# Moving the last 16 units of a pooling loop into the attention stage behind it

### What is the reference?

```python
def _L0_tok_ref(x, W, b, chunk_size):          # x (8, 8192, 128), chunk_size 16
    xr = x.reshape(Bq, n, chunk_size, Dq)
    logits = jnp.einsum('bncd,ed->bnce', xr, W) + b
    attn = jax.nn.softmax(logits, axis=-2)
    return jnp.sum(xr * attn, axis=-2)
...
h = _L0_tok_ref(x, ...)
h = h + _L0_attn_ref(_layernorm(h, axis=-1), ...)
h = h + _L0_ffn_ref(_layernorm(h, axis=-1), ...)
```

### Which lines change?

The loop pools 28 super-tiles. The other four (the 512 rows of the last batch) are 16 units spread over 22 turns of a new stage 0, with places in SEQUENCE of their own. They use the four banks that the attention steps use later: one for transposes, three for logits. Their buffers lie in tiles that are not yet in use. Attention's step (3, "a") of batch 0 waits for the last pooled rows on PE and ACT. The times in the list are set anew for all steps. The last four pairs of lags below are those of PE, ACT, POOL and DVE, in that order.

```diff
+SUPERS = B * S // SUPER
+EARLY = SUPERS - 4
...
-    NSUPER = B * S // SUPER
+    NSUPER = EARLY
...
+            for n in range(2):
+                sp.wait_ge(transposed, (EARLY + n - 1) * UNITS)
+                sp.dma_start(mem["x_late"][:, n], x_v[EARLY + n]).then_inc(loaded[n], 16)
...
-START = [0.0, 40.4, 79.8, 119.9, 159.7, 199.8, 239.1, 279.8]
+TURNS = [8.03, 11.62, 12.69, 15.27, 17.07, 19.83, 20.47, 21.28, 23.86, 24.71, 25.87, 28.59, 29.93, 32.59, 34.81,
+         35.30, 38.17, 43.93, 47.20, 51.56, 58.65, 61.06]
+START = [0.0, 40.1, 79.3, 119.6, 159.0, 198.9, 238.0, 278.6]
...
+    (1, "a"): 8.66, (1, "n"): 12.78, (1, "r"): 16.24, (1, "m"): 18.56, (1, "c"): 40.49, (2, "a0"): 51.71,
+    (2, "a1"): 52.87, (2, "z"): 56.66, (2, "r0"): 59.88, (2, "a2"): 61.79, (2, "a3"): 62.72, (2, "a4"): 64.57,
...
+SEQUENCE = sorted([(START[b] + at, b, stage, step) for b in range(B) for (stage, step), at in STEPS.items()]
+                  + [(at, turn, 0, "p") for turn, at in enumerate(TURNS)])
...
+    l_psX, l_psL = bank(0), [bank(n) for n in range(1, 4)]
...
+        def late_transposes(u):
+            n, k = u // UNITS, u % UNITS
+            pe.wait_ge(l_loaded[n % 2], 16 * (n // 2 + 1))
+            pe.wait_ge(copied, u)
+            for a in range(A):
+                mm = nc.tensor.transpose(l_psX[:, a * P:(a + 1) * P], l_xin[:, n % 2, k, a * D:(a + 1) * D],
+                                         ident[:, :])
+            mm.then_inc(transposed, 1)
+
+        def late_project(u):
+            pe.wait_ge(copied, u + 1)
+            pe.wait_ge(exped_l, u - 2)
+            nc.tensor.matmul(l_psL[u % 3], mem["tok_wT"][:, :], l_xT[u % 6], start=True, stop=True)\
+              .then_inc(projected, 1)
...
+        def s0p(turn, q):
+            for lag, step in ((3, late_subtract), (1, late_project), (0, late_transposes)):
...
+            for lag, step in ((2, late_bias), (3, late_exp), (0, late_copy)):
...
+            for lag, step in ((4, late_weigh), (6, late_scale)):
...
+            for lag, step in ((3, late_subtract), (5, late_sums), (1, late_max), (5, late_invert)):
...
         def s3a(b, q):
+            late_done(pe, b)
```

More of the change, by code:

```diff
@@ L49, in need @@
         eng.wait_ge(semaphore, value)
+SUPER, UNITS = 2048, 4
+A, GU = 4, 32
+SUPERS = B * S // SUPER
+EARLY = SUPERS - 4
 def pool_chunks(nc, mem, sem, x_dram, later, later_loaded):
-    SUPER, UNITS = 2048, 4
-    NSUPER = B * S // SUPER
-    A, GU = 4, 32
+    NSUPER = EARLY
     hT, ident, par, wT = mem["hT"], mem["ident"], mem["par"], mem["tok_wT"]
@@ L96, in pool_chunks @@
         ON_PE = (0, 2, 3)
+        sems = dict(loaded=loaded, transposed=transposed, copied=copied, logits=logits, maxed=maxed, biased=biased,
+                    subtracted=subtracted, subtracted_pe=subtracted_pe, exped=exped, weighted=weighted,
+                    esummed=esummed, wsummed=wsummed, ehalved=ehalved, inverted=inverted, pooled=pooled)
         def counted(units, u, v):
@@ L270, in _ @@
             pipeline(dve, 7, ((6, sums), (1, maximum), (3, subtract), (7, invert)))
+    return sems | dict(x_v=x_v)
 TILES = N // P
@@ L483, in begun @@
     return sum(PLACE_OF[(c, *other)] < PLACE_OF[(b, *me)] for c in range(B))
-START = [0.0, 40.4, 79.8, 119.9, 159.7, 199.8, 239.1, 279.8]
+LATE = (SUPERS - EARLY) * UNITS
+TURNS = [8.03, 11.62, 12.69, 15.27, 17.07, 19.83, 20.47, 21.28, 23.86, 24.71, 25.87, 28.59, 29.93, 32.59, 34.81,
+         35.30, 38.17, 43.93, 47.20, 51.56, 58.65, 61.06]
+START = [0.0, 40.1, 79.3, 119.6, 159.0, 198.9, 238.0, 278.6]
 STEPS = {
[12 rows of a table removed]
-}
-SEQUENCE = sorted((START[b] + at, b, stage, step) for b in range(B) for (stage, step), at in STEPS.items())
[12 rows of a table added]
+}
+SEQUENCE = sorted([(START[b] + at, b, stage, step) for b in range(B) for (stage, step), at in STEPS.items()]
+                  + [(at, turn, 0, "p") for turn, at in enumerate(TURNS)])
 PLACE_OF = {(b, stage, step): n for n, (_, b, stage, step) in enumerate(SEQUENCE)}
@@ L579, in attend_and_route, with slots_of, flat @@
     sg, hs = sb("r_silu", [P, NS, T]), sb("r_hidden", [P, NS, T])
+    def slots_of(*tiles):
+        return [t[:, n * 512:(n + 1) * 512] for t in tiles for n in range(t.shape[1] // 512)]
+    def flat(t, dims):
+        return t.rearrange(f"p {dims} -> p ({dims})")
+    l_xin = mem["x_late"]
+    l_xT = slots_of(flat(sg[:, :, :], "s t"), flat(hs[:, :, :], "s t"), flat(gT[:, :, :], "f t"))
+    l_ex = slots_of(flat(rows[:, :, :, :], "q j n"), flat(mem["e_rows"][:, :, :, :], "q j n"))
+    l_xe = slots_of(mem["wide"][4], xfT[:, :])
+    l_eh = [flat(t[:, :, :], "j e").rearrange("p (g c) -> p g c", g=GU) for t in (lg, rep, pos)]
+    l_shift = oc
+    l_minus = carve(P)
+    l_mx, l_mb = carve(2, GU), carve(4, GU)
+    l_esum, l_wsum, l_rec = carve(2, UNITS, GU), carve(2, UNITS, GU), carve(2, UNITS, GU)
     def ps(name, n=1):
@@ L692, in attend_and_route, with counted, wait_subtracted, late @@
         nc, mem, sem, ctx, xs, psR, psT, ring[0], (ring_used, 10 * B))
+    pool_sems = mem["pool"]
+    l_loaded, transposed, copied, maxed, biased = (pool_sems[n] for n in ("loaded", "transposed", "copied", "maxed",
+                                                                          "biased"))
+    projected, exped_l, weighted, esummed, wsummed = (pool_sems[n] for n in ("logits", "exped", "weighted", "esummed",
+                                                                             "wsummed"))
+    ehalved, inverted, pooled = (pool_sems[n] for n in ("ehalved", "inverted", "pooled"))
+    l_subtracted, l_subtracted_pe = pool_sems["subtracted"], pool_sems["subtracted_pe"]
+    minus_made = sem("l_minus_made")
+    FIRST, UPTO = EARLY * UNITS, SUPERS * UNITS
+    ON_PE = (0, 2, 3)
+    IN_HALVES = (0, 1, 2)
+    l_psX, l_psL = bank(0), [bank(n) for n in range(1, 4)]
+    b_tok = pc("tok_b")
+    def counted(units, u):
+        k = u % UNITS
+        return (u - k) * len(units) + UNITS * sum(w <= k for w in units)
+    def wait_subtracted(eng, u):
+        if u % UNITS in ON_PE:
+            eng.wait_ge(l_subtracted_pe, counted(ON_PE, u))
+        else:
+            eng.wait_ge(l_subtracted, counted((1,), u))
+    def late(turn, lag):
+        u = FIRST + turn - lag
+        return u if FIRST <= u < UPTO else None
+    def late_done(eng, b):
+        if b == 0:
+            eng.wait_ge(pooled, UPTO)
     def sent(b):
@@ L698, in on_sp @@
     def on_sp(sp):
+        for n in range(EARLY + 2, SUPERS):
+            sp.wait_ge(transposed, (n - 1) * UNITS)
+            sp.dma_start(l_xin[:, n % 2], pool_sems["x_v"][n]).then_inc(l_loaded[n % 2], 16)
         plan_sp_first(sp)
@@ L709, in on_pe, with late_subtract @@
     def on_pe(pe):
+        def late_transposes(u):
[11 more added lines that the diff above has]
+              .then_inc(projected, 1)
+        def late_subtract(u):
+            if u % UNITS not in ON_PE:
+                return
+            pe.wait_ge(minus_made, 1)
+            pe.wait_ge(biased, u + 1)
+            nc.tensor.matmul(l_psL[u % 3].rearrange("d (g c) -> d g c", g=GU), l_minus,
+                             l_mb[:, u % 4, :].unsqueeze(2).to_broadcast([P, GU, CHUNK]), start=False, stop=True,
+                             skip_group_check=True).then_inc(l_subtracted_pe, UNITS)
+        def s0p(turn, q):
+            for lag, step in ((3, late_subtract), (1, late_project), (0, late_transposes)):
+                u = late(turn, lag)
+                if u is not None:
+                    step(u)
         def s1a(b, q):
@@ L867, in s4t @@
             mm.then_inc(shared_mm, 1)
-        batch_pipeline(pe, {1: {"a": s1a, "c": s1c}, 2: {"a": s2a, "t": s2t},
+        batch_pipeline(pe, {0: {"p": s0p}, 1: {"a": s1a, "c": s1c}, 2: {"a": s2a, "t": s2t},
                             3: {"a": s3a, "v": s3v, "b": s3b, "n": s3n, "d": s3d},
@@ L875, in on_act, with late_copy, late_bias, late_exp @@
     def on_act(act):
+        def late_copy(u):
+            act.wait_ge(transposed, u + 1)
+            act.wait_ge(weighted, u - 5)
+            nc.scalar.activation(l_xT[u % 6].rearrange("d (g a q) -> d a g q", g=GU, a=A),
+                                 l_psX.rearrange("d (a g q) -> d a g q", a=A, g=GU), ACT.Copy).then_inc(copied, 1)
+        def late_bias(u):
+            act.wait_ge(maxed, u + 1)
+            if u >= FIRST + 4:
+                wait_subtracted(act, u - 4)
+            nc.scalar.activation(l_mb[:, u % 4, :], l_mx[:, u % 2, :], ACT.Identity, bias=b_tok).then_inc(biased, 1)
+        def late_exp(u):
+            wait_subtracted(act, u)
+            act.wait_ge(weighted, u - 3)
+            if u >= FIRST + 4:
+                if u % UNITS in IN_HALVES:
+                    act.wait_ge(ehalved, counted(IN_HALVES, u - 4))
+                else:
+                    act.wait_ge(esummed, u - 3)
+            src = l_psL[u % 3] if u % UNITS in ON_PE else l_shift[:, :]
```

(88 more changed lines are left out.)

### What did one profiled run look like?

One profiled execution on the slowest core, in us unless ns is written; L12 is line 12 of the kernel. 1 busy time (PEld: TensorE's weight loads), 2 busy tenths in 40 slices (PEclk: granted clock), 3 DMA queues, 4 the chain that ended last, 5 costly groups with the idle time before them and its releaser, 6 DMA issues.

```text
span 1020.4 us, 17472 instructions
## 1 busy us (share of the span) xinstructions
PE 822.1 (81%) x3870; PEld 554.4 (54%) x3870; DVE 708.9 (69%) x2020; ACT 539.8 (53%) x1170; POOL 688.3 (67%) x734
## 2 busy tenths in 40 slices
PE   6999999999367888878778876338888887887838
PEld 3555555555233554545445534227777776666637
DVE  3999999999698879889787663614444444444448
ACT  4777777777166665756656632113333333333348
POOL 3999999999710127677776677736777777777720
PEclk9999999999669989999999897759999999998969
DMA  5433433442160001111111139223444444444269
GB/s 197 152 123 127 156 128 123 139 148 82 40 142 0 1 9 51 41 40 43 45 43 41 46 131 423 104 67 100 111 111 111 108 108 108 112 111 106 78 252 343
DMA packets 82458, 112.30 MB, mean 110 GB/s; under 512 B 12368, under 2 KB 53712, under 8 KB 81360
## 3 DMA queue, kind: packets, MB, share of 16 engines
q1 hardware_dynamic: 63952, 80.69, 24.8%
q0 software_dynamic: 13312, 28.47, 8.4%
q10 hardware_dynamic: 5120, 2.30, 1.2%
HBM read 76.28 MB, written 35.13 MB: 109 GB/s over the span
## 4 chain that ended last, share of the span: by engine, by line
POOL 19%; PE 18%; issue 13%; DVE 11%; ACT 8%; DMA 2%; ACTq 1%; POOLq 0%; SPq 0%; DVEq 0%
POOL ys L1341 9%; POOL xs L1027 9%; PE ps_out L1370 5%; DVE hT L1521 3%; PE ps_ln_out L1393 2%; DVE arena L1086 2%; POOL ln_rstd L1003 2%; DVE arena L1089 1%; ACTq L1286 1%; PE ps_out L779 1%; PE ps_out L1365 1%; PE ps_out L1367 1%; ACT wide L942 1%; ACT arena L892 1%; ACT arena L902 1%
## 5 line engine op out<-in xcount | busy, mean ns | idle before, releaser
L1341 POOL DMA_INDIRECT ys<-wide,e_dest x224 | 214.6, 958 | 88.9 <-issue 54.9
L1027 POOL DMA_INDIRECT xs<-scatter_rows,r_slot_int x192 | 196.4, 1023 | 76.3 <-issue 53.6
L208 POOL TENSOR_TENSOR x_weighted<-x_T,x_exp 128x512 f32<-128x512 f32 x128 | 163.1, 1275 | 27.9 <-ACT x_exp L200 27.9
L162 PE MATMUL ps_logit<-x_T,tok_wT_sb 128*128 128x512 f32 x256 | 131.7, 597 | 0.0
L1370 PE MATMUL ps_out<-arena,wide 128*128 x384 | 104.0, 413 | 29.3 <-ACT half_x_hi L1406 20.6
L1414 ACT ACTIVATE wide<-ps_out 128x256 f32<-128x256 f32 x112 | 42.7, 383 | 130.5 <-PE ps_out L1370 100.6
L154 PEld LDWEIGHTS ps_xT<-ident,x_in 128*128 128x128 f32 x512 | 64.6, 142 | 76.1 <-issue 75.6
L180 ACT ACTIVATE x_T<-ps_xT 128x512 f32<-128x512 f32 x128 | 76.4, 597 | 53.1 <-PE ps_xT L154 53.1
L1370 PEld LDWEIGHTS ps_out<-arena,wide 128*128 128x128 f32 x384 | 72.8, 202 | 51.6 <-issue 43.0
L170 PE MATMUL ps_logit<-x_max_bias,x_minus 128*128 128x512 f32 x192 | 98.6, 595 | 0.9 <-ACT x_max_bias L187 0.9
L233 DVE TENSOR_REDUCE x_max<-ps_logit 128x32 f32<-128x512 f32 x128 | 87.5, 683 | 13.8 <-PE ps_logit L162 13.7
(11 more groups left out here) (252 smaller groups left out, 1806.9 us busy)
## 6 DMA issues: line engine op xcount, KB each, us to landing
x_in<-in_x SPq DMA_DIRECT2D x32, 1024.0 KB, 5.3
e_rows<-xs SPq DMA_DIRECT2D x192, 70.0 KB
arena<-ys SPq DMA_DIRECT2D x16, 768.0 KB, 15.2
arena<-in_gu SPq DMA_DIRECT2D x4, 2048.0 KB
xs<-p_zeros SPq DMA_DIRECT2D x4, 1120.0 KB, 12.7
arena<-in_down SPq DMA_DIRECT2D x4, 1024.0 KB
ys<-wide,e_dest POOLq DMA_INDIRECT x224
xs<-scatter_rows,r_slot_int POOLq DMA_INDIRECT x192
```

Source lines behind the costliest of these rows:

```text
L162: nc.tensor.matmul(psL[v % R][:, :], wT[:, :], xT[:, v, :], start=True, stop=True)\
L208: nc.gpsimd.tensor_tensor(xe[:, v % R, :], xT[:, v, :], ex[:, v % R, :], ALU.mult)\
L1027: nc.gpsimd.indirect_dma_start(out=xs, out_offset=bass.IndirectOffsetOnAxis(ap=sli[:, q, k:k + 1], axis=0), in_=rows[:, q, k // K, :], in_ ...
L1341: pool.indirect_dma_start(out=ys, out_offset=bass.IndirectOffsetOnAxis(ap=dest[:, q, n:n + 1], axis=0), in_=yb[:, q, n, :], in_offset=None ...
```

### What were the times without the change?

| what | value |
|---|---|
| median of 3 runs | 1022.77 us (1018.61 to 1023.4) |
| the profiled execution | 1022.23 us, span 1020.4 us |
| PE / DVE / POOL / ACT busy | 822.1 / 708.9 / 688.3 / 539.8 us |
| last work of the pooling loop | 268.4 + 0.45 us |
| first work of the attention stage on PE | 275.20 us |
| the routing norm's root of batch 0 on POOL | 349.89 us |

### What happened to the run time?

The kernel now needs 1.2% more time.

The changed kernel takes 1034.89 us (median; 1031.54 to 1035.67) against 1022.05 us: a ratio of 1.0125, 95% interval 1.009 to 1.0159. Taken a second time on another chip it took 1031.60 us, ratio 1.0091 (1.0073 to 1.0109). It is slower by 8 to 13 us. One of the seven runs of before on the second chip took 1156.78 us in a slow state, at a granted clock of 0.725 against 0.925 to 0.933 in the others, and is left out of the ratio. Both times lie in the predicted range, on the side that the prediction gave 0.34; its likeliest case, 1024 us, was too low.

What follows compares the result with a forecast made beforehand. The prediction took the pooling loop as balanced, PE busy throughout and DVE for 228.37 of 236 us, with moved DVE work delaying the first batch. It summed 1022.8 - 32.2 + 33.4 = 1024 us, 80% range 1009 to 1036.

Steps and rivals of the forecast that it cites:

- the side that the prediction gave 0.34: Whole kernel: ends slower than before by over 0.5%, chance 0.34; within 0.5% had 0.37, faster by over 0.5% had 0.29.
- its likeliest case: Whole kernel: batches start some 33 us later on a start 32 us earlier, giving 1024 us.
- Saved in the loop: Pooling loop: taking out 16 units at 2.01 us each saves 32.2 us; drain and the set-up behind it stay.
- Nothing is hidden: Attention start: first batch's second stage waits for 16 x 1.945 = 31.1 us of DVE work; idle DVE time is scarce there.
- The turns are slower than in the loop: Moved turns: one-bank chain of projection, transposes, copy takes 2.2 to 2.4 us against 2.01; sixteen turns lose 3 to 6 us.
- About 4 us of start and drain are filled with batch work: Moved turns: batch work fills about 4 us of their start and drain.
- The sum: Whole kernel: 32.2 us saved in the loop against 33.4 us of later batch start, 1022.8 - 32.2 + 33.4 = 1024 us.
- The way to end slower that was named: Attention start: turns and batch steps wait for each other, 2.7 us a turn, first batch 43 us later, about 1034 us.
- the faster way: First batches' waits, 5.8 us of DVE idle in 320 to 340, shrink as more is ready: near 1010 us.

### Why was the prediction right in its range and too low in its likeliest case?

**The main cause.** The kernel is slower because the 16 units cost 45.8 us in the attention stage (1031.60 us with them, 985.76 without) and 32.2 us in the loop (1018.00 us with the same list of times and all units in the loop). Nothing of them was hidden, and two stalls came on top: the rotary tables of the first batch, which hold DVE in the units' midst, and the chain of transposes, copy and projection in each turn. With the tables moved ahead of the first unit the kernel took 1024.01 us (ten runs, in two groups near 1021 and 1027); with a second bank for the transposes, and these first in the turn, 1029.04; with both 1021.64, no difference from before that can be told (ratio 0.9977 to 1.0001). The 32.2 us compares two chips and runs that lie 10 us apart; the traces give the same picture, with 42.7 us more up to the first batch's first rotation against 29.8 us saved in the loop.

**Saved in the loop: 32.2 us said.** The unit was priced at 2.01 us from the number of DVE instructions in a window from 10 to 246 us, but that window takes in the filling of the pipeline: the 7.6 us in which DVE was idle in it all lie before 30 us, and from 34 to 246 us it was busy throughout. The reciprocals' spacing of 7.77 us for four units gives 1.94, or 31.1 us for 16. In the trace the loop ended 29.8 us earlier, since it also started its first units about 1.3 us later.

**Nothing is hidden, as DVE's work has to be done ahead of the first batch: right.** 31.1 us of DVE work was said to stand ahead of the first batch's rotations, and 32.4 us was measured (36.5 us more DVE time up to the first rotation, less 4.1 us by which other lines grew). Leaving the turns out brought the first rotation from 305.81 to 263.03 us.

**The turns are slower than in the loop: right, with the size as estimated.** 2.2 to 2.4 us was said, for the chain of projection, transposes and copy on one bank; the transposes of successive turns start 2.25 us apart, and 2.02 with a second bank and the transposes put first in the turn. That the one bank makes the chain is not shown: its copy ended 1.0 us before the next transposes began, so the order of the steps held the turn.

**About 4 us of start and drain are filled with batch work: this step failed.** The batch work in the turns' midst did not fill gaps, it made one: DVE's idle time up to the first rotation rose from 3.2 to 9.3 us. The rotary tables, a step of the first batch, hold DVE for 7.2 us between two turns, and PE, ACT and GpSimd wait 4 to 5.5 us for the maximum behind them. They are longer there, 3.2 + 4.2 us instead of 1.7 + 2.7, as GpSimd's products run beside them. Put ahead of the first unit they take 1.9 + 2.7 us, and the kernel is 5 to 10 us faster (7.6 by the medians). The prediction took the order of steps on DVE only to say what comes before the first batch, and did not look at which of the first batch's steps come between the turns.

**The sum.** It was 33.4 us of delay against 32.2 saved; it is 42.7 against 29.8, 13.0 us at the first rotation. The 33.4 is not worked out: 16 turns of 2.2 to 2.4 us less 4 us are 31.2 to 34.4. The way to end slower that was named, 2.7 us a turn and a batch 43 us late, had the size: 42.7/16 is 2.67. Its mechanism, turns and batch steps that wait for each other, holds for the tables; the chain in each turn and the bare DVE work of 32.4 us are the rest, and an undisturbed turn took 2.25 us. So it is partly luck that this way's 1034 us is what the first chip measured.

**Left out: the new list itself.** With only the times changed the kernel took 1018.00 us, about 5 us less (0.5 to 6 by the interval). The shrinking of the gap from 13.0 us at the first rotation to 8.6 at the last scatter fits it: between these two marks every trace with the new list takes 2 to 9 us less than the 379.7 us of the kernel before. Gains in the waits between 320 and 340 us, which the prediction named as the faster way, were not separated from it.

### What carries over to other kernels?

Work that leaves a loop in which an engine is busy throughout, as DVE was here, helps only where that engine has time to spare ahead of what waits; here DVE had 3.2 us in the 17.8 us up to the first rotation, so 32 us of units could not hide however well they were placed. A pipeline across four engines that is written into another schedule stops whole when one of them gets a long foreign step in its midst: put such steps where the pipeline fills, and give the pieces the order and the buffers that they had. Try the new schedule without the moved work: it may be the better part of the change, and a change measured as a whole hides that.

### What did the runs show of the hardware?

Two kinds of DVE instruction that read and write SBUF became longer beside GpSimd's products. The sums for the tables (two tensors read) took 1107 ns on average in the turns' midst and 738 ns ahead of them; the products with a scalar (one tensor read) took 857 and 533. One by one it is clearer: of the four sums in the midst the two beside GpSimd's work took 1.75 and 1.20 us, and the two behind it, with GpSimd idle, 0.74 each. GpSimd's product beside them took 1.45 us instead of 1.27. The reductions, which read one tensor, did not: 675 ns for the weighted sums in the turns and 674 in the loop, both beside GpSimd.

The Trainium skill says in "SBUF — State Buffer", section "Who interferes with whom", that DVE and GpSimd share a pair of SBUF ports, and that a DVE instruction with two SBUF inputs, or in a mode that uses both ports, and a GpSimd instruction that reads SBUF lock each other out for a whole instruction, while a reduction never contends on this chip. The traces agree with it, by the numbers just given.

TensorE's granted clock differed from run to run of one kernel, and the time with it. With the tables first, five runs took 1020.94 to 1021.74 us at mean clocks of 0.930 to 0.936, and the other five 1026.29 to 1027.38 us at 0.925 to 0.928. These are means over the whole run, where 1 is 2.4 GHz and the lower level, 1.2 GHz, counts 0.5. So a difference of 5 us between two single runs tells little here. What made the clock differ was not tried.
